# Rounding of expert weight pieces moved from GpSimd to ScalarE in the random-feature stage of a graph transformer kernel

## The chip, the core and the metric

The kernel runs on one core of a Trainium2 chip. The metric is the device time of one execution in microseconds, as the median of several runs. Engines are called by their short names: PE (TensorE), DVE (VectorE), ACT (ScalarE), POOL (GpSimd) and SP (SyncE). PEld is PE's weight load, SPq and ACTq are DMA issues of SP and ACT.

## What is computed

The reference is a two-layer graph transformer on 1250 nodes of width 1024. The change touches only the stage of the second layer that computes attention with random features, and what is done beside it:

```python
def _kernel_features(x, random_matrix):
    x_proj = jnp.einsum('bhsd,dm->bhsm', x, random_matrix)
    return (jax.nn.elu(x_proj) + 1.0) * INV_SQRT_M
q = (x @ Wq + bq).reshape(B, S, H, hd).transpose(0, 2, 1, 3)      # H=16, hd=64, M=256
k = (x @ Wk + bk).reshape(B, S, H, hd).transpose(0, 2, 1, 3)
q_prime, k_prime = _kernel_features(q, random_matrix), _kernel_features(k, random_matrix)
kv = jnp.einsum('bhsm,bhsd->bhmd', k_prime, v)
out = jnp.einsum('bhsm,bhmd->bhsd', q_prime, kv) / normalizer
...
# later, mixture of 8 experts: silu(x @ Wg) * (x @ Wu) @ Wd for the two best experts of a node
```

## The kernel before

Products of fp32 matrices are made of three passes (`mm3`, lines 76 to 78): each operand is split into a high half, which is the value rounded to fp32r, and a low half, which is the value minus the high half. One "gemm step" is three such matmuls of 128x128 by 128x418.

`feature_attention` (line 1783) works on eight pairs of heads, p = 0 to 7. A pair has a **K part**: for ten tiles of tokens, j = 0 to 9, PE projects the keys on the random matrix (line 1975), ACT makes relu and exp of them (`relu_exp`, lines 2004 and 2006, two instructions of 128x512), DVE adds the two to the features (line 2078), and PE multiplies them with the values (`kv_product`, line 1940). Projection j waits for the features of tile j-2. Then ACT copies the sum out of PSUM (line 2024, after `kv_used`), PE turns it (`turn_sums`, line 1949), DVE builds a table. Then comes the **Q part**: for twelve pieces of queries, x = 0 to 11, taken two at a time, PE projects (line 1994), ACT makes relu and exp of 128x418, DVE the features (line 2098), PE the output (`out_product`, line 1957) and DVE divides by the norm. PE fills its time in both parts with gemm steps: 16 in the K part finish the queries of this pair (chunks 6p+4 and 6p+5, the last four steps of them behind `kv_product` 9, two on each side of `turn_sums`), and 32 in the Q part make the keys and queries of the next pair.

Beside this a **stream of turns** runs through the buffer `raw`, which has two slots. A pair has 11 turns: turn 0 is `item0` (key weights of the next pair), turns 1 to 4 are the pieces u0 to u3 of the experts' weights, turn 5 is `item1` (query weights of the next pair), turns 6 to 10 are the pieces u4 to u8. u8 has 384 columns, all others 1024. SP loads a turn into its slot (line 1853) when the turn two before it is split; POOL rounds it into the high half (`tensor_copy`, line 1892) and subtracts (line 1894, which signals `split`); SP stores both halves of a piece to `moe_hi` and `moe_lo` (lines 1858 and 1859). A pair's stores stand in SP's queue ahead of the load two turns later. After each piece `beside(pool, n)` makes POOL issue an indirect DMA that adds 125 edge counts into memory (line 219), one after the other: each waits for the one before to land. There is one of these per piece, two behind u8 of the first four pairs. `item0` of a pair waits for the chunk 6p+2, `item1` for the chunk 6p+5; PE's first gemm step on `item0`'s weights waits for its split. All engines' programs are in-order queues, and their order is fixed by the loops.

Of the kernel before, what the change touches and what calls it, by code (L numbers as in the profile page):

```python
# [7 lines left out]
F32, F32R, I32, BF16 = mybir.dt.float32, mybir.dt.float32r, mybir.dt.int32, mybir.dt.bfloat16  # L8
ALU, ACT, AX = mybir.AluOpType, mybir.ActivationFunctionType, mybir.AxisListType
# [49 lines left out]
MOE_PIECES = tuple((e, lo, min(ITEM, WPE - lo)) for e in range(NEXP) for lo in range(0, WPE, ITEM))  # L59
# [21 lines left out]
def gps_kernel(nc, a, out):  # L81
    ctx, main = ExitStack(), ExitStack()

    def sb(name, shape, dt):
        return main.enter_context(nc.sbuf_tensor(name, shape, dt))
# [9 lines left out]
    def sem(name):  # L95
        phase_sems.append(nc.alloc_semaphore(name))
        return phase_sems[-1]
# [11 lines left out]
    with ctx, main:  # L109
# [4 lines left out]
        raw = sb("raw", [P, 2, ITEM], F32)  # L114
        wh = sb("wh", [P, 4, ITEM], F32R)
        wl = sb("wl", [P, 4, ITEM], F32R)
# [1666 lines left out]
        def feature_attention(beside):  # L1783
# [4 lines left out]
            name = "fa"  # L1788
# [11 lines left out]
            raw_in = [sem(f"{name}_raw{s}") for s in range(2)]  # L1800
            PARTS = len(MOE_PIECES) // KT
# [3 lines left out]
            def turn_of(n):  # L1805
                u = n % PARTS
                return n // PARTS * TURNS + (1 + u if u < Q_TURN - 1 else 2 + u)

            m_out = [sem(f"{name}_moe_stored{s}") for s in range(2)]
            rounded = sem(name + "_high_half")  # L1810
            m_high, m_low = [wh[:, 2 + s, :] for s in range(2)], [wl[:, 2 + s, :] for s in range(2)]
            stored = [sem(f"{name}_stored{s}") for s in range(2)]
            rm_in, split, chunk_done, chunk_out = (sem(name + x) for x in ("_rm_in", "_split", "_chunk_done", "_chunk_evicted"))
# [18 lines left out]
            def k_bank(w, j):  # L1832
                b = (1, 3)[j % 2]
                return ps[0:w, b:b + 2, 0:M]
# [4 lines left out]
            def k_ex(w, j):  # L1839
                return halves_of(ex, w, j)  # L1840

            def q_bank(x):

                return (5, 0)[x % 2]

            with nc.Block(name) as block:
# [38 lines left out]
                @block.gpsimd  # L1885
                def _(pool):
                    carried["next"] = 2

                    def halve(at, high, low):
                        size = high.shape[-1]  # L1890
                        pool.wait_ge(raw_in[at % 2], 16 * (at // 2 + 1))
                        pool.tensor_copy(high, raw[:, at % 2, 0:size]).then_inc(rounded, 1)  # L1892
                        pool.wait_ge(rounded, at + 1)
                        pool.tensor_tensor(low, raw[:, at % 2, 0:size], high.bitcast(F32), ALU.subtract).then_inc(split, 1)  # L1894

                    def halve_item(p, q):
                        at, size = TURNS * p + (Q_TURN if q else 0), ITEM if p < KT - 1 else 5 * P
                        pool.wait_ge(chunk_done, CHUNKS * p + 3 * q + 3)
                        halve(at, wh[:, q, 0:size], wl[:, q, 0:size])

                    pool.sem_inc(split, 2)
                    for p in range(KT):
                        halve_item(p, 0)
                        for u in range(PARTS):
                            n = PARTS * p + u
                            if u == Q_TURN - 1:
                                halve_item(p, 1)
                            if n >= 2:
                                pool.wait_ge(m_out[n % 2], 32 * (n // 2))
                            size = MOE_PIECES[n][2]  # L1910
                            halve(turn_of(n), m_high[n % 2][:, 0:size], m_low[n % 2][:, 0:size])
                            beside(pool, n)
                    pool.wait_ge(c_added, 16 * ET)

# [86 lines left out]
                @block.scalar  # L2001
                def _(act):
                    def relu_exp(dst, src, count):
                        act.activation(dst, src, ACT.Relu, scale=-1.0).then_inc(relued, 1)  # L2004
                        act.wait_ge(relued, count)
                        act.activation(dst, dst, ACT.Exp, scale=-1.0).then_inc(exped, 1)  # L2006

                    def store(p):
                        act.wait_ge(att, p * 3 + 3)
                        act.dma_start(att_s[p], tmp[:, 2 + p % 2, :]).then_inc(stored[p % 2], 16)  # L2010

                    for p in range(KT):
                        for j in range(TT):
                            w = TOKS[j]
                            if j >= 3:
                                act.wait_ge(kfeat, p * TT + j - 2)
                            elif p:
                                act.wait_ge(qfeat, p * PIECES - 2 + j)
                            act.wait_ge(kproj, p * TT + j + 1)
                            relu_exp(k_ex(w, j), k_bank(w, j), p * ACTS + j + 1)  # L2020
                            if p and j == 3:
                                store(p - 1)
                        act.wait_ge(kv_used, p * TT + TT)
                        act.copy(kv_rows, ps[0:VW, 0, 0:2 * M]).then_inc(kv_moved, 1)
                        for x in range(PIECES):
                            if x < 3:
                                act.wait_ge(kfeat, p * TT + TT)
                            else:
                                act.wait_ge(qfeat, p * PIECES + x - 2)
                            act.wait_ge(qproj, p * PIECES + x + 1)  # L2030
                            relu_exp(ex[:, x % 3, 0:CH], ps[:, q_bank(x), 0:CH], p * ACTS + TT + x + 1)
                    store(KT - 1)
                    for s in range(2):
                        act.wait_ge(stored[s], 16 * (KT // 2))
# [568 lines left out]
        with_scratch("vh", lambda: node_major(counts_beside("vh"), layernorm("ln2", unsummed=(KT - 1,))))  # L2603
        end_phase()
        with_scratch("fa", lambda: feature_attention(counts_beside("fa")), 5674)
        end_phase()
        with_two_more_tiles("gcn", lambda: product("gcn", h_s, None, k_tiles=TT, per=5 * P, parts=2, load=x2_s, fetch=4, fetch_from=att_s, following=a["l1_o"], prep=FromCounts("gcn_prep")))
# [94 lines left out]
```

## Time and profile before

| what | us |
|---|---|
| median of 3 runs before | 2627.73 (2623.73 to 2631.27) |
| the profiled execution | 2637.68 |
| its span in the profile | 2635.9 |
| random-feature stage, first key projection to the last DVE operation | 1319.3 to 1839.2 |
| PE busy over the span | 2193.5 (83%) |
| ACT busy over the span | 572.6 (22%) |
| POOL busy over the span | 1219.9 (46%) |

Times in the trace are counted from the span's start. A row of the timeline has the start, the duration, the engine, the line, the operation and its operands; in brackets the idle time of the engine ahead of it and what ended it. A pair of heads takes 63.7 us in the middle of the stage (first key projections of two successive pairs at 1445.87 and 1509.59).

### The profile page before, as it was taken

The page shows a single profiled execution, that of the slowest core. Times are in us where ns is not written, and L with a number is a line of the kernel's source. Part 1 is how long each engine was busy: PE and PEld are TensorE (multiplying, and loading weights), DVE is VectorE, ACT ScalarE, POOL GpSimd, SP SyncE. Part 2 cuts the span into 40 slices and gives each one's busy share as a digit, 9 for nine tenths or more (in the row PEclk, how much of TensorE's full clock was granted, in tenths as well). Part 3 has the DMA queues.
Part 4 walks back from the last instruction along what each step waited for, and adds up shares of the span by engine and source line. Part 5 has one row for each costly group of instructions (what it writes and reads, how often), then busy time and mean ns, then how long its engine had stood idle before and what let it go on. Part 6 is the DMA issues. An engine that isn't in the chain of part 4 may idle for free. (4 is left out here: it accounts for less than half of the span.)

```text
span 2635.9 us, 32081 instructions
## 1 busy us (share of the span) xinstructions
PE 2193.5 (83%) x12447; PEld 1937.4 (74%) x12447; DVE 1128.2 (43%) x1551; ACT 572.6 (22%) x920; POOL 1219.9 (46%) x715
## 2 busy tenths in 40 slices
PE   4999879777387565899999999996798983799997
PEld 4988868577387554899966666662798983789896
DVE  7676847654334594422145555554403104111111
ACT  4212223310010212100043333332101021112221
POOL 2187868433333364544378888887223100111111
PEclk9999989888688676899999999997899965899999
DMA  6654556597654201432166667776612149487963
GB/s 234 240 113 102 106 150 158 65 175 108 144 117 77 64 1 40 139 76 57 27 217 225 221 222 224 239 235 210 248 43 97 57 142 384 128 282 253 317 205 55
DMA packets 253528, 408.35 MB, mean 155 GB/s; under 512 B 145864, under 2 KB 170207, under 8 KB 247011
## 3 DMA queue, kind: packets, MB, share of 16 engines
q1 hardware_dynamic: 80556, 280.01, 30.7%
q0 software_dynamic: 148512, 58.56, 15.0%
q10 hardware_dynamic: 24342, 68.19, 8.4%
q8 instruction: 77, 1.26, 0.2%
q14 instruction: 41, 0.33, 0.0%
HBM read 252.26 MB, written 153.74 MB: 154 GB/s over the span
## 5 line engine op out<-in xcount | busy, mean ns | idle before, releaser
L76 PE MATMUL ps<-rh,wh 128*128 128x418 f32 x1344 | 505.4, 376 | 116.5 <-DVE rl L1470 75.5
L219 POOL DMA_INDIRECT cnt_flat<-edge_counts x160 | 325.6, 2035 | 373.8 <-DMA cnt_flat<-edge_counts 323.4
L77 PE MATMUL ps<-rl,wh 128*128 128x418 f32 x1344 | 482.4, 359 | 0.0
L78 PE MATMUL ps<-rh,wl 128*128 128x418 f32 x1344 | 481.4, 358 | 0.0
L76 PE MATMUL ps<-wh,rh 128*128 128x256 f32 x1280 | 370.0, 289 | 45.8 <-DVE xres L802 23.7
L211 POOL DMA_INDIRECT w_flat<-edge_weights x160 | 336.2, 2101 | 143.7 <-issue 59.0
L76 PEld LDWEIGHTS ps<-rh,wh 128*128 128x128 f32 x1344 | 260.1, 194 | 172.4 <-issue 122.5
L77 PE MATMUL ps<-wl,rh 128*128 128x256 f32 x1280 | 367.2, 287 | 0.0
L78 PE MATMUL ps<-wh,rl 128*128 128x256 f32 x1280 | 367.1, 287 | 0.0
L76 PEld LDWEIGHTS ps<-wh,rh 128*128 128x128 f32 x1280 | 248.8, 194 | 49.0 <-DVE xres L802 25.3
L77 PEld LDWEIGHTS ps<-rl,wh 128*128 128x128 f32 x1344 | 261.1, 194 | 7.3 <-issue 3.6
L78 PEld LDWEIGHTS ps<-rh,wl 128*128 128x128 f32 x1344 | 259.9, 193 | 3.6
L77 PEld LDWEIGHTS ps<-wl,rh 128*128 128x128 f32 x1280 | 248.7, 194 | 0.0
L78 PEld LDWEIGHTS ps<-wh,rl 128*128 128x128 f32 x1280 | 248.3, 194 | 0.0
L1894 POOL TENSOR_TENSOR wl<-raw,wh 128x1024 fp32r<-128x1024 f32 (+2 forms) x88 | 195.8, 2225 | 7.5
L2438 POOL DMA_INDIRECT slot_x<-xn_tok,route_ints x27 | 26.3, 975 | 338.6 <-POOLq L102 166.8
L2004 ACT ACTIVATE fa_scratch<-ps 128x418 f32<-128x418 f32 (+2 forms) x176 | 96.9, 551 | 336.4 <-PE ps L1994 175.0
L76 PE MATMUL ps<-expert_high,slot_x_high 128*128 x432 | 142.8, 331 | 14.3 <-SPq L2431 10.1
L1892 POOL CAST wh<-raw 128x1024 fp32r<-128x1024 f32 (+2 forms) x88 | 141.6, 1609 | 27.8 <-PE ps L78 25.4
L77 PE MATMUL ps<-expert_low,slot_x_high 128*128 x432 | 139.9, 324 | 0.0
L78 PE MATMUL ps<-expert_high,slot_x_low 128*128 x432 | 139.9, 324 | 0.0
L2098 DVE SCALAR_TENSOR_TENSOR fa_scratch<-ps,fa_scratch 128x418 f32<-128x418 f32 x96 | 57.0, 594 | 120.9 <-ACT fa_scratch L2006 119.9
(341 smaller groups left out, 3451.3 us busy)
## 6 DMA issues: line engine op xcount, KB each, us to landing
raw<-moe SPq DMA_DIRECT2D x64, 512.0 KB, 5.2
moe_hi<-wh SPq DMA_DIRECT2D x64, 512.0 KB, 2.6
moe_lo<-wl SPq DMA_DIRECT2D x64, 512.0 KB, 4.1
expert_high<-moe_hi SPq DMA_DIRECT2D x16, 1376.0 KB, 14.6
expert_low<-moe_lo SPq DMA_DIRECT2D x16, 1376.0 KB, 18.6
w_flat<-small_rows POOLq DMA_DIRECT2D x4, 4096.0 KB, 26.7
raw<-w_flat POOLq DMA_DIRECT2D x24, 512.0 KB, 5.7
expert_high<-moe_hi SPq DMA_DIRECT2D x8, 1536.0 KB, 25.0
```

The lines of the kernel that those rows point to most:

```text
L76: pe.matmul(out, lh, rh, start=first, stop=False)
L77: pe.matmul(out, lh, rl, start=False, stop=False)
L78: return pe.matmul(out, ll, rh, start=False, stop=last)
L211: pool.indirect_dma_start(out=w_flat[c][:, :], out_offset=bass.IndirectOffsetOnAxis(ap=self.w_index[:, t:t + 1], axis=0), in_=self.weight[ ...
L219: pool.indirect_dma_start(out=cnt_flat[:, :], out_offset=bass.IndirectOffsetOnAxis(ap=self.c_index[:, t:t + 1], axis=0), in_=self.count[:, ...
L1892: pool.tensor_copy(high, raw[:, at % 2, 0:size]).then_inc(rounded, 1)
L1894: pool.tensor_tensor(low, raw[:, at % 2, 0:size], high.bitcast(F32), ALU.subtract).then_inc(split, 1)
L2004: act.activation(dst, src, ACT.Relu, scale=-1.0).then_inc(relued, 1)
L2098: dve.scalar_tensor_tensor(qf[:, x % 4, :], ps[:, q_bank(x), 0:CH], 0.0, ex[:, x % 3, 0:CH], ALU.max, ALU.add).then_inc(qfeat, 1)
L2438: pool.indirect_dma_start(out=slot_x[:, t % 2, :], out_offset=None, in_=xn_tok[:, :], in_offset=bass.IndirectOffsetOnAxis(ap=to.slot_token ...
```

## The change

ACT gets a function `round_piece(n)` that makes the high half of an expert piece. It is called at nine fixed places of each pair: behind `relu_exp` of the key tiles j = 1, 3, 5, 7, 9 for u0 to u4, and behind `relu_exp` of the query pieces x = 1, 4, 7, 10 for u5 to u8. It waits for the load of the piece and for the stores that last used the slot of the high half. POOL no longer rounds the pieces; it waits for ACT's `piece_rounded` and makes the subtraction. The two items of each pair stay with POOL as they were. Loads, stores and count additions are the same and stand in the same order.

```diff
-            rounded = sem(name + "_high_half")
+            rounded, piece_rounded = sem(name + "_high_half"), sem(name + "_moe_piece_rounded")
+            ROUND_AFTER_K, ROUND_AFTER_Q = (1, 3, 5, 7, 9), (1, 4, 7, 10)
...
-                            size = MOE_PIECES[n][2]
-                            halve(turn_of(n), m_high[n % 2][:, 0:size], m_low[n % 2][:, 0:size])
+                            size, at = MOE_PIECES[n][2], turn_of(n)
+                            pool.wait_ge(piece_rounded, n + 1)
+                            pool.tensor_tensor(m_low[n % 2][:, 0:size], raw[:, at % 2, 0:size],
+                                               m_high[n % 2][:, 0:size].bitcast(F32), ALU.subtract).then_inc(split, 1)
                             beside(pool, n)
...
+                    def round_piece(n):
+                        size, at = MOE_PIECES[n][2], turn_of(n)
+                        act.wait_ge(raw_in[at % 2], 16 * (at // 2 + 1))
+                        if n >= 2:
+                            act.wait_ge(m_out[n % 2], 32 * (n // 2))
+                        act.copy(m_high[n % 2][:, 0:size], raw[:, at % 2, 0:size]).then_inc(piece_rounded, 1)
...
+                            if j in ROUND_AFTER_K:
+                                round_piece(PARTS * p + ROUND_AFTER_K.index(j))
...
+                            if x in ROUND_AFTER_Q:
+                                round_piece(PARTS * p + len(ROUND_AFTER_K) + ROUND_AFTER_Q.index(x))
```

ACT's queue at the end of a K part and the start of the Q part, in the kernel before (`fa_scratch<-ps` is relu, `fa_scratch<-fa_scratch` is exp, the COPY of 65x512 takes the K part's sum out of PSUM):

```order
573 L2004 ACTIVATE fa_scratch<-ps 128x512
574 L2006 ACTIVATE fa_scratch<-fa_scratch 128x512
575 L2004 ACTIVATE fa_scratch<-ps 128x512
576 L2006 ACTIVATE fa_scratch<-fa_scratch 128x512
577 L2004 ACTIVATE fa_scratch<-ps 98x512
578 L2006 ACTIVATE fa_scratch<-fa_scratch 98x512
579 L2024 COPY fa_scratch<-ps 65x512
580 L2004 ACTIVATE fa_scratch<-ps 128x418
581 L2006 ACTIVATE fa_scratch<-fa_scratch 128x418
```

The same place of the same pair in the changed kernel (the three CASTs are the pieces u3, u4 and u5):

```order
577 L2020 CAST wh<-raw 128x1024
578 L2007 ACTIVATE fa_scratch<-ps 128x512
579 L2009 ACTIVATE fa_scratch<-fa_scratch 128x512
580 L2007 ACTIVATE fa_scratch<-ps 98x512
581 L2009 ACTIVATE fa_scratch<-fa_scratch 98x512
582 L2020 CAST wh<-raw 128x1024
583 L2036 COPY fa_scratch<-ps 65x512
584 L2007 ACTIVATE fa_scratch<-ps 128x418
585 L2009 ACTIVATE fa_scratch<-fa_scratch 128x418
586 L2007 ACTIVATE fa_scratch<-ps 128x418
587 L2009 ACTIVATE fa_scratch<-fa_scratch 128x418
588 L2020 CAST wh<-raw 128x1024
```

The cast of u4 now stands in ACT's queue between the exp of the last key tile and the copy that PE's `turn_sums` waits for.

POOL's queue at the pieces around a pair's `item1`, before:

```order
150 L1892 CAST wh<-raw 128x1024
151 L1894 TENSOR_TENSOR wl<-raw,wh 128x1024
152 L219 DMA cnt_flat<-edge_counts 1605248x1
153 L1892 CAST wh<-raw 128x1024
154 L1894 TENSOR_TENSOR wl<-raw,wh 128x1024
155 L1892 CAST wh<-raw 128x1024
156 L1894 TENSOR_TENSOR wl<-raw,wh 128x1024
157 L219 DMA cnt_flat<-edge_counts 1605248x1
```

and in the changed kernel:

```order
138 L1913 TENSOR_TENSOR wl<-raw,wh 128x1024
139 L219 DMA cnt_flat<-edge_counts 1605248x1
140 L1893 CAST wh<-raw 128x1024
141 L1895 TENSOR_TENSOR wl<-raw,wh 128x1024
142 L1913 TENSOR_TENSOR wl<-raw,wh 128x1024
143 L219 DMA cnt_flat<-edge_counts 1605248x1
```

The pieces' casts are gone from POOL's queue, those of the items remain, and the count additions stand where they stood.

## Rows read from the trace of the kernel before

**Rows 1.** Busy time by stretch: pair 2, and the last Q part.

```profile
core 0: us, PE busy (x) PEld busy (x) DVE busy (x) ACT busy (x) POOL busy (x), PEclk, DMA share, GB/s
1450.00:1515.00 65.00, 61.11 (x278) 40.42 (x277) 34.62 (x50) 25.09 (x45) 53.97 (x32) 1.00 0.69 221
1775.00:1840.00 65.00, 43.91 (x133) 17.72 (x133) 29.51 (x41) 21.35 (x39) 53.00 (x32) 0.75 0.69 222
```

**Rows 2.** Timeline of pair 2, K part: projection 0, ACT at the five places, copy.

```profile
1445.87 0.70 PE L1975 MATMUL ps<-small_rows,tmp 64*128 64x256 f32 x4
...
1452.71 0.63 ACT L2006 ACTIVATE fa_scratch<-fa_scratch 128x512 f32<-128x512 f32 x1
...
1457.82 0.63 ACT L2006 ACTIVATE fa_scratch<-fa_scratch 128x512 f32<-128x512 f32 x1
...
1462.35 0.63 ACT L2006 ACTIVATE fa_scratch<-fa_scratch 128x512 f32<-128x512 f32 x1
...
1466.28 0.63 ACT L2006 ACTIVATE fa_scratch<-fa_scratch 128x512 f32<-128x512 f32 x1
...
1467.91 0.60 ACT L2004 ACTIVATE fa_scratch<-ps 128x512 f32<-128x512 f32 x1 [1.00 <-PE ps L1975]
...
1470.18 0.63 ACT L2006 ACTIVATE fa_scratch<-fa_scratch 98x512 f32<-98x512 f32 x1
...
1472.77 0.59 ACT L2024 COPY fa_scratch<-ps 65x512 f32<-65x512 f32 x1 [1.96 <-PE ps L1940]
...
1475.23 0.30 PEld L1994 LDWEIGHTS ps<-tmp,small_rows 64*128 64x128 f32 x4 [0.28 <-issue]
```

**Rows 3.** Timeline of pair 2, POOL: split of item0 and u0, cast of u4.

```profile
1453.44 1.86 POOL L1892 CAST wh<-raw 128x1024 fp32r<-128x1024 f32 x1
...
1457.70 1.04 POOL L1892 CAST wh<-raw 128x1024 fp32r<-128x1024 f32 x1
1458.82 2.37 POOL L1894 TENSOR_TENSOR wl<-raw,wh 128x1024 fp32r<-128x1024 f32 x1
...
1486.99 1.03 POOL L1892 CAST wh<-raw 128x1024 fp32r<-128x1024 f32 x1
```

**Rows 4.** Timeline of pair 2, SP's load issue behind the split of u0.

```profile
1462.06 0.79 SPq L1853 DMA_DIRECT2D raw<-moe  x1
```

**Rows 5.** Groups by shape over the span: a cast of the same operands on ACT.

```profile
L1772 ACT CAST wh<-raw 128x1024 fp32r<-128x1024 f32 x14 | 14.0, 1045 | 184.5 <-PE ps L78 157.6 <-issue 27.0
```

**Rows 6.** Line 1853, all 88 loads: time from issue to landing.

```profile
DMA to landing us min/median/max: 3.4/5.2/7.2
```

**Rows 7.** Line 1853, the one load at 1318.40, issued with no store ahead of it.

```profile
DMA to landing us min/median/max: 3.5/3.5/3.5
```

**Rows 8.** Line 219 in the stage: landing of the count additions.

```profile
DMA to landing us min/median/max: 3.5/5.5/8.1
```

**Rows 9.** Timeline on PE behind an idle time of 5.36 us, in a later stage.

```profile
2015.26 0.69 PE L76 MATMUL ps<-rh,wh 128*128 128x418 f32 x1 [5.36 <-DVE rl L1470]
...
2019.54 0.35 PE L76 MATMUL ps<-rh,wh 128*128 128x418 f32 x1
```

**Rows 10.** Busy time by stretch, columns as in rows 1, behind that idle time.

```profile
2016.00:2020.00 4.00, 4.00 (x14) 3.84 (x14) 3.70 (x3) 1.99 (x2) 2.69 (x2) 0.56 0.98 317
```

**Rows 11.** Timeline of pair 2, Q part: pieces 2 to 5, and exp of piece 10.

```profile
1482.22 0.52 ACT L2004 ACTIVATE fa_scratch<-ps 128x418 f32<-128x418 f32 x1 [3.82 <-PE ps L1994]
...
1484.36 0.59 DVE L2098 SCALAR_TENSOR_TENSOR fa_scratch<-ps,fa_scratch 128x418 f32<-128x418 f32 x1 [0.40 <-ACT fa_scratch L2006]
...
1485.61 1.57 PE L1957 MATMUL ps<-fa_scratch 128*128 128x418 f32 x4
...
1489.72 0.55 ACT L2006 ACTIVATE fa_scratch<-fa_scratch 128x418 f32<-128x418 f32 x1
...
1491.26 0.59 DVE L2098 SCALAR_TENSOR_TENSOR fa_scratch<-ps,fa_scratch 128x418 f32<-128x418 f32 x1
...
1505.66 0.56 ACT L2006 ACTIVATE fa_scratch<-fa_scratch 128x418 f32<-128x418 f32 x1
```

More of the change, by code:

```diff
@@ L1887, in _, with halve @@
                     carried["next"] = 2
-                    def halve(at, high, low):
+                    def halve(at, high, low, item):
                         size = high.shape[-1]
@@ L1892, in halve @@
                         pool.tensor_copy(high, raw[:, at % 2, 0:size]).then_inc(rounded, 1)
-                        pool.wait_ge(rounded, at + 1)
+                        pool.wait_ge(rounded, item + 1)
                         pool.tensor_tensor(low, raw[:, at % 2, 0:size], high.bitcast(F32), ALU.subtract).then_inc(split, 1)
@@ L1898, in halve_item @@
                         pool.wait_ge(chunk_done, CHUNKS * p + 3 * q + 3)
-                        halve(at, wh[:, q, 0:size], wl[:, q, 0:size])
+                        halve(at, wh[:, q, 0:size], wl[:, q, 0:size], 2 * p + q)
                     pool.sem_inc(split, 2)
```

## The prediction

> **What bounds the kernel now.** I read the busy time by stretch first. In a middle pair of heads PE is busy for 61.11 of 65 us at full clock, ACT for 25.09, POOL for 53.97 [rows 1]. So until the last pair PE's work sets the pace of the stage (63.7 us a pair), and POOL, which is to be relieved, has waits of its own and sets nothing: its cast of u4 runs at 1486.99 [rows 3], long behind the K part in which ACT is to make it. In the last pair there are no gemm steps left; its Q part is a chain PE, ACT, DVE, PE at a partly lowered clock (0.75 in the mean) [rows 1]. The second view is the timeline of pair 2, which gives the moments at which ACT comes by the nine places. The third is the loads: how long from a split to the next raw data in the same slot.
>
> Every time below with a plus is counted from the pair's first key projection, 1445.87 [rows 2].
>
> **What is removed.** 72 casts of POOL, 1.04 us each when nothing lies over them [rows 3], some 70 us in all (64 full and 8 small ones). They lie beside PE's work. I cost them at nothing: PE has 61 of 65 us without them, and at the stage's end it is DVE's last division that comes last (1839.2), not POOL.
>
> **What is added, as busy time.** ACT takes a cast of the same operands in 1045 ns [rows 5]. Before the even tiles j = 2 to 8 ACT waits 1 us (1.00 at 1467.91, j = 8; the four are alike or longer [rows 2]), and before query pieces x = 2 and 8 some 3.8 us (3.82 at x = 2 [rows 11]). The casts behind j = 1, 3, 5, 7, 9 and x = 1, 7 fit there if their data is there. The one behind x = 4 delays the exp of x = 5, which ended at 1489.72 + 0.55 = 1490.27, by 1.05 to 1491.32; DVE comes to these features only at 1491.26, since it makes two norms first [rows 11]. So 0.1 us. Behind x = 10 two divisions of DVE stand in the same way. Busy time alone costs 0 to 0.3 us a pair.
>
> **What is added, as waits.** This is the large term. ACT now waits in its queue for the load of each piece, and a load is issued only when the turn two before is split. Follow the slots through the K part:
>
> - ACT comes by at the ends of the exps: +7.5 (u0), +12.6 (u1), +17.1 (u2), +21.0 (u3), +24.9 (u4); behind them the copy of the K sum starts at +26.9 and the first query projection at +29.4 [rows 2].
> - One step of a slot is: split ends at 1461.19, the load is issued at 1462.06, so 0.85 us later, behind the two stores [rows 3, 4]; it lands 5.2 us later in the median [rows 6], 3.5 where no store is ahead [rows 7]; cast 1.05 [rows 5]; subtraction 2.37 [rows 3]. That is 9.5 us a step, for every second turn.
> - Item0 can be split only behind u8 of the pair before, cast behind x = 10, some 3.4 us before this pair begins (that exp ended at 1506.2, and the next pair began at 1509.6 [rows 11]), and behind its count addition: with one addition item0's split ends at about +3, with two (each lands after 5.5 us [rows 8]) at about +9. In pair 2 before, its cast began only at +7.6 [rows 3].
> - u1 is therefore loaded at +3 to +9 and lands by +7 to +14. ACT is at +12.6. Cast and subtraction end at +16 to +17.
> - u3 is loaded 0.85 later, lands at +22.1 to +22.9, ACT has been there since +21.0: it waits 1 to 2 us. Its split ends at +25.5 to +26.4, and up to a microsecond later where POOL is held by a count addition (each waits for the one before, 5.5 us [rows 8], while the places are 4 to 5 us apart).
> - u4's load must wait for that: issued at +26.4 to +28.3, landed at +31.6 to +33.5, cast until +32.6 to +34.6. Behind this cast in ACT's queue stands the copy, which was at +26.9. PE waits for the copy in `turn_sums`; behind that stand the last two gemm steps and the whole Q part.
>
> So each K part becomes longer by 5.7 to 7.7 us; I take 7.0. Eight pairs: **56 us**. Nothing gives it back, since PE's 61 us of work still stand in the same order. The ends for the range: all landings at 3.5 give 3 us a pair, 24 in all; all at the 7.2 of the slowest load [rows 6] give 10.6 a pair, 85.
>
> Then u5. Item1 waits for the chunk that ends with the K part (+29.4 and the shift), POOL needs 1.04 + 0.1 + 2.37 = 3.5 us, the load, with no store ahead, 3.5, the cast 1.05: 8.1 us behind that chunk. The relu of x = 2 was 7.0 behind it (1475.2 to 1482.22 [rows 2, 11]): ACT is late by 1.1 to 2. The features of x = 3 were ready at 1484.95 and PE came to their product, the second half of a group of 1.57 us from 1485.61, at about 1486.3 [rows 11]: 1.3 us of cover. What is left is 0 to 0.7 a pair; I take **2 us** in all.
>
> **PE's clock.** PE now stands idle for 6 to 7 us in each K part, after nothing of the kind in the stage (granted clock 1.00 [rows 1]). In a later stage, behind an idle time of 5.36 us, PE's matmuls started at half speed, and the full clock was back at 2019.54, 4.3 us after the first; in the four microseconds from 2016 the granted clock was 0.56 [rows 9, 10]. A stretch of 4.3 us at 1.2 instead of 2.4 GHz loses about 2 us. Seven pairs have PE's full work behind that gap: **14 us** (0 to 24, by 0 and 3.4 a pair).
> The Trainium skill, TensorE: Matmul & The Clock Gate, section "HAM oscillation — how this bites in real kernels", describes the same in a kernel that waited for a transfer before each tile: the clock falls in every wait and every tile starts cold. By that rule, with which the trace agrees in the stretch just named, the 14 us belong in the sum (72 rather than 58).
>
> **The sum.** 56 + 2 + 14 = 72 us on the profiled execution's 2637.68, so 2710; it lies 9.95 above the median of the runs, 2627.73, which gives 2700 for the median after.
>
> **Rivals.**
> - *Ring late, clock unharmed* (15%): the gap is cut by some work or falls so that the clock stays up. 58 us: 2686.
> - *Loads land early* (12%): POOL's casts no longer stretch the turns and a load lands at 3.5 to 4.5 us as it does alone [rows 7]. For it: only three transfers of 512 KB a turn. Against it: the median of 5.2 with DMA engines at 0.69 [rows 1], and the stage asks for its loads more densely in the K part. 24 to 35 us and a part of the clock's: 2662.
> - *It spreads* (10%): the late K part also delays the next pair's item0, count additions bunch at 8.1 us [rows 8], or ACT's late relu of x = 2 shows in full. 12 to 14 us a pair: 2730.
> - *Not slower* (4%): u4's data lies in its slot by +24.9, because POOL without casts runs a whole part ahead. Then every cast sits in idle time of ACT, PE keeps its 63.7 us a pair, and the time is 2628. It would decide in favour of this if item0 of each pair were split by about -5 and u1 did not wait for ACT's place at +12.6; it does, and two slot steps of 9.5 us from there end behind +31. A gain of more than the bound has no mechanism but the last pair's tail; 1 of the 4%.
>
> **How the numbers follow.** My forecast (72 us, ring and clock) has 59%. The range of 8 in 10 takes in it, the rival without the clock, and the near parts of the two beside them, 37 to 100 us above before: 2665 to 2728. What a measurement of this kernel can tell from no change is about 0.3%, 8 us: faster 0.01, the same 0.03, slower 0.96.
>
> **What the profile after would show.** If right: ACT's waits gain DMA `raw` ahead of the casts, the longest (5 us or more) at u4, one per pair, a short one at u3 and a few at u5; the copy starts at about +34; the first query projection at +36 to +37; the Q part stays at about 34 us; PE waits for the copy once a pair, with clock marks below 1 behind it; POOL waits for ACT, not the reverse. A pair takes 71 to 73 us. If the K part is unchanged and pairs take 63.7, the ring is wrong; if the pairs grow in the Q part, the cover at x = 5 and 11 is; if the clock stays at 1.00, the 14 us fall.

## The result, and the profile after

| | before | after |
|---|---|---|
| time, median, us | 2629.5 (4 runs, 2623.73 to 2631.64) | 2726.01 (4 runs, 2717.38 to 2734.34) |
| ratio, 95% interval | | 1.037 [1.0323, 1.0417] |
| profiled execution, its own time, us | 2637.68 | 2734.34 |
| random-feature stage, first key projection to last DVE operation, us | 519.9 | 611.5 |
| mean K part of a pair, us | 29.3 | 39.8 |
| mean Q part, pairs 0 to 6, us | 34.3 | 35.4 |

The change costs 96.5 us in the medians and 96.7 between the two profiled executions, of which 91.5 lie in the stage that was changed. The profiled execution after also came to this stage 6.5 us later than the one before; nothing that the change touches stands ahead of it, and the executions of the same kernel differ by that much.

The page after, busy time by engine:

```profile
PE 2223.4 (81%) x12447; PEld 1954.0 (72%) x12447; DVE 1125.5 (41%) x1551; ACT 635.7 (23%) x992; POOL 1149.2 (42%) x643
```

ACT has 63 us more than before and POOL 71 us less: the casts did go over. PE has 30 us more for the same 12447 matmuls, so its matmuls took longer; the windows below show the lowered clock. The waits of the stage after the change (engine, line, what it waited for, then us in total, times, longest):

```profile
ACT wh L2020 <- DMA raw<-moe: 108.7, 34, 8.5
POOL wl L1913 <- ACT wh L2020: 102.3, 44, 8.2
...
PE ps L1952 <- ACT fa_scratch L2036: 43.2, 8, 7.0
```

The first line is new: ACT stands 108.7 us in front of casts whose data has not landed. The last is its echo: PE at `turn_sums` (L1952) waits for ACT's copy (L2036), once a pair.

The timeline of pair 3 after, from its first key projection at 1551.71. It answers to [rows 2 to 4, 11]:

```profile
1559.10 1.03 ACT L2020 CAST wh<-raw 128x1024 fp32r<-128x1024 f32 x1
...
1563.78 0.78 SPq L1854 DMA_DIRECT2D raw<-moe  x1
...
1564.18 1.03 ACT L2020 CAST wh<-raw 128x1024 fp32r<-128x1024 f32 x1
...
1571.07 1.04 ACT L2020 CAST wh<-raw 128x1024 fp32r<-128x1024 f32 x1 [2.27 <-DMA raw<-moe]
...
1574.11 1.97 PE L1943 MATMUL ps<-fa_scratch,xres 128*65 128x256 f32 x4 [2.76 <-DVE fa_scratch L2092]
...
1574.94 1.04 ACT L2020 CAST wh<-raw 128x1024 fp32r<-128x1024 f32 x1 [0.52 <-DMA raw<-moe]
...
1576.29 1.98 POOL L219 DMA_INDIRECT cnt_flat<-edge_counts  x1 [0.19 <-issue]
...
1577.53 3.13 POOL L1913 TENSOR_TENSOR wl<-raw,wh 128x1024 fp32r<-128x1024 f32 x1
...
1581.52 0.91 SPq L1854 DMA_DIRECT2D raw<-moe  x1
...
1587.21 1.04 ACT L2020 CAST wh<-raw 128x1024 fp32r<-128x1024 f32 x1 [5.60 <-DMA raw<-moe]
1588.16 0.57 ACT L2036 COPY fa_scratch<-ps 65x512 f32<-65x512 f32 x1
...
1588.78 0.70 PE L1952 MATMUL ps<-cst,fa_scratch 65*128 65x65 f32 x4 [4.12 <-ACT fa_scratch L2036]
...
1598.87 1.04 ACT L2020 CAST wh<-raw 128x1024 fp32r<-128x1024 f32 x1 [3.31 <-DMA raw<-moe]
```

Read the casts of ACT: u0 and u1 find their data, u2 waits 2.27 us, u3 0.52, u4 5.60, and u5 3.31. The load of u4 (1581.52) is issued 0.86 us behind the end of u3's subtraction (1577.53 + 3.13 = 1580.66) and ACT could cast it 5.69 us later. The copy stands right behind that cast, at +36.45 instead of +26.9, and PE's `turn_sums` right behind the copy.

The same in windows (columns as in rows 1; the first is the K part to the copy, then copy to first query projection, then the Q part), and below them a stretch of the same K part behind the wait for u2:

```profile
1551.71:1588.16 36.45, 27.99 (x123) 16.41 (x122) 13.16 (x17) 16.98 (x26) 23.20 (x12) 0.89 0.70 222
1588.16:1591.60 3.44, 2.82 (x10) 2.26 (x10) 0.88 (x4) 0.57 (x2) 0.00 (x0) 0.50 0.00 0
1591.60:1627.15 35.55, 35.37 (x145) 24.11 (x144) 19.34 (x26) 15.46 (x28) 23.43 (x12) 0.97 0.60 193
...
1574.10:1580.10 6.00, 5.99 (x16) 2.42 (x16) 1.38 (x2) 2.59 (x4) 5.81 (x3) 0.50 0.63 197
```

The granted clock is 0.50, the lower of TensorE's two levels (1.2 GHz), in the 3.44 us behind the copy, which took 2.46 before. And it had already fallen once in the same K part, behind the wait for u2: two groups of L1943 took 1.97 us there where their like took 1.02 to 1.11.

**Where the 92 us lie.** From the first key projection to pair 7's first query projection, the trace splits into three sums:

| us | before | after | difference |
|---|---|---|---|
| key projection to copy, 8 pairs | 214.3 | 291.2 | +76.8 |
| copy to first query projection, 8 pairs | 19.7 | 27.6 | +7.8 |
| first query projection to next pair, 7 pairs | 240.4 | 247.9 | +7.4 |

The differences are taken before rounding. I call these K sum, C sum and Q sum below, and give each kernel's difference to before in this order.

### The profile page after: what moved, and what is told of

It reads as the page before. It is cut to its first block and busy times, and to the rows that moved or that the text cites. A ratio compares the mean times of both kernels' runs of the same rounds, so it can differ in the third digit from the quotient of the medians.

```text
span 2732.6 us, 32151 instructions
## 1 busy us (share of the span) xinstructions
PE 2223.4 (81%) x12447; PEld 1954.0 (72%) x12447; DVE 1125.5 (41%) x1551; ACT 635.7 (23%) x992; POOL 1149.2 (42%) x643
## 5 line engine op out<-in xcount | busy, mean ns | idle before, releaser
L76 PE MATMUL ps<-rh,wh 128*128 128x418 f32 x1344 | 511.8, 381 | 117.5 <-DVE rl L1470 75.4
L1913 POOL TENSOR_TENSOR wl<-raw,wh 128x1024 fp32r<-128x1024 f32 (+1 forms) x72 | 171.9, 2388 | 102.3 <-ACT wh L2020 102.3
L1943 PE MATMUL ps<-fa_scratch,xres 128*65 128x256 f32 (+1 forms) x320 | 90.8, 409 | 33.5 <-DVE fa_scratch L2092 33.4
L2092 DVE SCALAR_TENSOR_TENSOR fa_scratch<-ps,fa_scratch 128x512 f32<-128x512 f32 x80 | 55.2, 690 | 132.7 <-ACT fa_scratch L2009 131.0
```

The source lines that it names most:

```text
L76: pe.matmul(out, lh, rh, start=first, stop=False)
L1913: pool.tensor_tensor(m_low[n % 2][:, 0:size], raw[:, at % 2, 0:size], m_high[n % 2][:, 0:size].bitcast(F32), ALU.subtract).then_inc(split, 1)
L1943: last = pe.matmul(ps[0:VW, 0, M * h:M * h + M], v4[0:w, j, 2 * p + h, :], kf[0:w, j % 3, M * h:M * h + M], start=(j == 0 and h == 0), sto ...
L2092: dve.scalar_tensor_tensor(halves_of(kf, w, j), k_bank(w, j), 0.0, k_ex(w, j), ALU.max, ALU.add).then_inc(kfeat, 1)
```

## The experiments

Theory 1 is the prediction's: the casts as work are free, the cost is that ACT waits, in order, for data which comes late through the two slots of `raw` (the ring), with the copy behind it. Theory 2 is that the casts themselves are dear: they push exps and relus and so PE. Each run has its own comparison with the kernel before, on the same chip. The median of before was 2642.49 us beside idle_casts, u4_on_pool, late_places and load_first, 2638.01 beside q_only, warm_after, att_late and no_counts, and 2620.47 beside k_only, q_only_late and late_att_late; so ratios are compared, and not times.

### The casts' work without their waits: idle_casts

To the kernel before, ACT gets casts of scratch data at the nine places, slightly longer than the real ones (1.32 us at a full place in the trace, against 1.04); POOL keeps the real ones.

```diff
+                    def idle_cast(n):
+                        for _ in range(4 if MOE_PIECES[n][2] == ITEM else 2):
...
+                            act.copy(spare_cast, rh[:, 0, 0:142].bitcast(F32)).then_inc(done, 1)
...
+                            if j in (1, 3, 5, 7, 9):
+                                idle_cast(PARTS * p + j // 2)
...
+                            if x in (1, 4, 7, 10):
+                                idle_cast(PARTS * p + 5 + x // 3)
```

> The kernel before, with casts added to ACT's queue at the nine places of every pair that wait for nothing: four casts of 128x142 (two at u8's place) from a tile that is resident, into scratch that nobody reads, about 1.1 us a place. POOL keeps its own casts. This measures ACT's busy time at those places without any wait for data. Theory 1 (ACT's waits for the loads are the cost, as forecast): 0 to +6 us against the kernel before, since the places lie in idle time of ACT or under DVE's norms. Theory 2 (the casts themselves lengthen the chain PE, ACT, DVE, PE): 72 times 1 us and more, +70 to +95 us.

Measured: 2646.55 us, ratio 1.0012 [0.9984, 1.0039]. K, C and Q sums +0.5, 0.0, +2.5. Theory 2 falls. ACT has room for the casts; what it has no room for is waiting.

### u4 back on POOL: u4_on_pool

```diff
+            ON_ACT = (0, 1, 2, 3, 5, 6, 7, 8)
...
+                            if u in ON_ACT:
+                                pool.wait_ge(piece_rounded, len(ON_ACT) * p + ON_ACT.index(u) + 1)
+                            else:
+                                pool.wait_ge(raw_in[at % 2], 16 * (at // 2 + 1))
...
+                                pool.tensor_copy(m_high[n % 2][:, 0:size], raw[:, at % 2, 0:size]).then_inc(rounded, 1)
```

> The changed kernel, but u4 is rounded by POOL as before; the eight other pieces stay with ACT at their places. Theory 1 (the chain of slot steps u0/u1, u3, u4, and in ACT's queue u4's cast ahead of the copy of the K sum): the waits at u4, 55 us in the changed kernel, go, and with them most of PE's idle time and of the lowered clock behind it; what stays are the waits at u2, u3 and u5: +20 to +40 us against the kernel before, K part 31 to 34 us instead of 40. Theory 2: one of nine casts less, so 10 us less than the changed kernel, about +86.

Measured: 2680.39 us, 1.0156 [1.0112, 1.02]. K, C and Q sums +31.2, 0.0, +4.8. One cast of nine taken off ACT gives back 56 of the 92 us, and the C sum, where the clock was low, returns to 19.7. But the K part is still 3.9 us too long a pair. The remaining waits in front of casts are 63.0 us (25 waits, the longest 5.7).

So u4 is the largest single place, and there is a second one within the K part.

### The same casts, placed later: late_places

```diff
-            ROUND_AFTER_K, ROUND_AFTER_Q = (1, 3, 5, 7, 9), (1, 4, 7, 10)
+            ROUND_AFTER_K, ROUND_AFTER_Q = (1, 4, 7, 9), (3, 5, 7, 9, 11)
```

> The changed kernel with the nine places moved: behind key tiles 1, 4, 7, 9 (u0 to u3) and query pieces 3, 5, 7, 9, 11 (u4 to u8), so that two successive pieces of one slot lie 9 us or more apart. As many casts as in the changed kernel. Theory 1: waits of ACT for raw fall from 109 us to under 25, the K part goes back to about 30 us, +4 to +20 us against the kernel before. Theory 2: no difference from the changed kernel, about +95.

Measured: 2651.14 us, 1.0037 [1.0014, 1.006]. K, C and Q sums +6.8, +0.1, +0.3. All 72 casts are on ACT and the loss is 8 to 9 us. The waits of the stage show why:

```profile
ACT wh L2020 <- DMA raw<-moe: 8.5, 8, 2.3
```

8.5 us instead of 108.7. What the nine fixed places cost is their positions, not their number. All eight waits that are left lie in pairs 1 to 4, which are the pairs behind a u8 with two count additions, and the longest of each is at u1 (1.05 to 2.33 us); that the second addition causes them is likely, but no run took it alone.

### Loads issued ahead of the stores: load_first

SP issues a load first and then the stores, one turn further back, so that a load has no store ahead of it.

```diff
+                    for t in range(TURNS * KT + 2):
...
+                            load(t, a["moe"][e, :, lo:lo + size], size)
...
+                        if t - 2 in piece_at:
+                            store(piece_at[t - 2])
```

> The changed kernel with SP issuing the load of a slot ahead of the two stores of the piece just split, where before the change and after it the stores came first. A step of a slot becomes shorter by the 0.85 us of issue and by 1 to 2 us of landing (5.3 with stores ahead, 3.5 without). Two such steps lie in front of u4. Theory 1: 4 to 6 us a pair less, 30 to 50 us less than the changed kernel, +45 to +65 against the kernel before. Theory 2: no difference from the changed kernel.

Measured: 2739.73 us, 1.0361 [1.0318, 1.0404]. K, C and Q sums +83.1, +7.9, +10.1: no gain over the change itself, and the expectation is missed. The waits moved instead of going:

```profile
POOL cnt_flat L219 <- DMA cnt_flat<-edge_counts: 107.6, 37, 7.7
...
ACT wh L2015 <- DMA raw<-moe: 78.9, 20, 8.6
...
ACT wh L2015 <- DMA moe_lo<-wl: 35.3, 16, 4.8
```

Waits for `raw` fell by 30 us, and 35.3 us in front of the same casts are now for the store of the low half. The slots of the halves are a second ring of two: delay a store to favour a load, and the cast two pieces on waits for the store. POOL waits 31 us more for its count additions too (76.7 us after the change).

### Only the Q part's casts: q_only

```diff
-            ON_ACT = (0, 1, 2, 3, 5, 6, 7, 8)
+            ON_ACT = (5, 6, 7, 8)
```

> The changed kernel, but ACT rounds only the four pieces of the Q part (u5 to u8, behind x = 1, 4, 7, 10); u0 to u4 are rounded by POOL as before. The K part then has no added work or wait on ACT. Theory 1: the K part stays at 29.4 us and the cost is what u5 waits for beyond its cover and the slightly later relus of x = 5 and 11: +3 to +15 us against the kernel before. Theory 2, in the form that is left after the idle casts (any wait of ACT for a load goes to the end in full, wherever it stands): four of nine, +40 us.

Measured: 2662.15 us, 1.0092 [1.0061, 1.0124]. K, C and Q sums 0.0, +0.1, +28.4. I had expected 3 to 15 us. POOL, which casts u0 to u4 here, is later at `item1`, whose split must end before u5 is loaded. Pair 2, whose key projection is at 1450.67:

```profile
1487.46 2.39 POOL L1899 TENSOR_TENSOR wl<-raw,wh 128x1024 fp32r<-128x1024 f32 x1
...
1489.88 0.33 SPq L1855 DMA_DIRECT2D raw<-moe  x1
...
1493.46 1.04 ACT L2034 CAST wh<-raw 128x1024 fp32r<-128x1024 f32 x1 [10.24 <-DMA raw<-moe]
```

The split ends at +39.2, u5 lands 3.6 us after its issue, and ACT, come by for x = 1, has waited 10.24 us. The eight waits at u5, of this kind, are all of this kernel's waits for `raw` (52.3 us). PE's clock fell behind the longer ones too (0.92 to 0.96 over the Q parts of pairs 1 to 4), so the 28.4 us hold a share of the clock. A place that was good enough beside a fast POOL is 10 us early beside a slow one.

### The same with later places: q_only_late

```diff
-            ROUND_AFTER_K, ROUND_AFTER_Q = (1, 3, 5, 7, 9), (1, 4, 7, 10)
+            ROUND_AFTER_K, ROUND_AFTER_Q = (1, 3, 5, 7, 9), (5, 7, 9, 11)
```

> As the run with u5 to u8 on ACT and u0 to u4 on POOL, with its places moved from x = 1, 4, 7, 10 to x = 5, 7, 9, 11. There the K part stood at 29.4 us and the Q part grew from 34.3 to 40 us, all of it at u5, which ACT waited for up to 10.2 us behind x = 1: POOL had come to item1 only 39 us into the pair, and u5 landed at +42.7. Behind x = 5 ACT is at +44. If that lag of POOL is the cause, the waits go: 0 to +6 us against the kernel before. If it is the casts in the Q part themselves, +25 us as there.

Measured: 2621.24 us, 1.0008 [0.9982, 1.0034]. K, C and Q sums 0.0, 0.0, +1.0: nearly all of the 28 us were the places. The waits did not go, as I had expected; 24.2 us of them are left (14 waits, the longest 3.0), but at these places they cost PE 1.0 us. So a wait of ACT is not a cost by itself. It is one where it holds up what PE needs next.

### Only the K part's casts: k_only

```diff
-            ON_ACT = (5, 6, 7, 8)
+            ON_ACT = (0, 1, 2, 3, 4)
```

> The changed kernel, but ACT rounds only u0 to u4 (behind j = 1, 3, 5, 7, 9); u5 to u8 are rounded by POOL. The two slot steps in front of u4 are as in the changed kernel, and POOL's longer turns in the Q part make the next item0 and u1 no earlier. Theory 1: the K part stays at 38 to 41 us, the Q part goes back to about 34.4: +75 to +92 us against the kernel before. If each wait counted by the number of casts (five of nine): +53.

Measured: 2708.18 us, 1.0338 [1.0299, 1.0377]. K, C and Q sums +69.2, +7.9, +10.4. The five K places carry 87.5 of the 92 us by themselves. The expectation has the K part right (38.9 us), but not the Q part: it took 35.8 us in the mean and did not go back to 34.4, although ACT casts nothing there. The window of pair 2's Q part, columns as above:

```profile
1484.18:1520.10 35.92, 35.81 (x145) 24.52 (x144) 19.34 (x26) 12.22 (x24) 28.55 (x17) 0.95 0.66 208
```

The Q parts before ran at 1.00 and took 34.35 us. Here the granted clock is 0.95 or 0.96 in each of the seven, and the timeline shows no wait of PE in any of them. So the 18.3 us of the C and Q sums are here the lowered clock behind the wait for the copy, without any cast or wait at u5 to u8.

### PE kept busy in the gap: warm_after

30 matmuls whose result is not used stand ahead of PE's wait for the copy.

```diff
+                        pe.wait_ge(chunk_out, CHUNKS * p + 5)
+                        for _ in range(30):
+                            pe.matmul(ps[:, 6, 0:CH], rh[:, 0, 0:P], rl[:, 0, 0:CH], start=True, stop=True)
                         pe.wait_ge(kv_moved, p + 1)
```

> The changed kernel with 30 extra matmuls of 128x418 a pair (5.7 us at full clock, result unused) that PE makes ahead of its wait for the copy of the K sum, where it is idle for 5 to 8 us. It measures the price of the lowered clock behind that gap. Theory with the clock term: the granted clock stays at 1.00 behind the copy and 10 to 16 us of the changed kernel's time go (it lost 7.9 us between copy and first query projection and 7.4 us in the Q parts against the kernel before): about +80 against the kernel before. Without a clock term: no difference from the changed kernel within its noise, about +95.

Measured: 2713.05 us, 1.0296 [1.0262, 1.0329]. K, C and Q sums +77.3, +3.7, +3.0. The K sum stays (ACT's wait for u4 in pair 2 is 7.72 us, 7.20 in the change), C and Q fall by 8.6 us of their excess of 15.3. The window from copy to first query projection in pair 2, columns as above:

```profile
1495.67:1497.88 2.21, 1.67 (x11) 1.30 (x10) 0.88 (x4) 0.58 (x2) 0.00 (x0) 1.00 0.00 0
```

2.21 us at clock 1.00, against 3.44 at 0.50 in pair 3 of the change. In pairs 3, 4 and 7 the added matmuls ran past the copy and gave back what they saved (3.8 to 4.1 us from copy to projection). So at least 8.6 us of the 15.3 are PE's clock.

### ACT's own store moved to the Q part: att_late

```diff
-                            if p and j == 3:
-                                store(p - 1)
...
+                            if p and x == 5:
+                                store(p - 1)
```

> The changed kernel with ACT's store of the pair before (627 KB to memory) issued behind x = 5 of the Q part instead of behind j = 3 of the K part. In the changed kernel u2's load, issued at +12 to +13, takes 7.3 to 8.8 us to land, against 5.3 for the others, and ACT waits 2.1 to 4.0 us for it. If the store is what it shares the DMA engines with: that landing falls to 5.5, ACT's wait at u2 to under 1 us, the K part shrinks by 1 to 3 us, 8 to 20 us less than the changed kernel. If the three transfers of the slots alone make it late: no difference.

Measured: 2715.57 us, 1.0299 [1.0273, 1.0325]. K, C and Q sums +62.5, +7.9, +8.5: the K sum is 14.3 us shorter than with the store at j = 3. The load of u2 is in flight together with that store. How long the loads issued about +12 took to land, first pair 3 of the change, and in the next fence pair 3 of att_late:

```profile
DMA to landing us min/median/max: 7.3/7.3/7.3
```

```profile
DMA to landing us min/median/max: 5.6/5.6/5.6
```

In pairs 1 to 7 that load took 7.3 to 8.8 us in the change and 5.3 to 6.4 here, and ACT's mean wait for u2 fell from 2.87 to 0.74 us.

### No count additions: no_counts

The 76 count additions of the stage are left out, so this kernel does less than the reference asks.

```diff
-                        "fa": ([1] * 8 + [2]) * 4 + [1] * 36}
+                        "fa": [0] * 72}
```

> The changed kernel without the 76 count additions of this stage (they are left out, so the sums of the graph product behind it are not complete). It tells what of the slot steps is POOL waiting for the addition before. Theory 1 without a share of the additions: the same as the changed kernel. With them (a subtraction behind an addition starts 1 to 2 us late and takes 3.13 instead of 2.37 us, and item0 of a pair waits behind two of them): one to four us a pair, 10 to 30 us less than the changed kernel. The K part would still be 34 to 37 us, since the two slot steps in front of u4 remain.

Measured: 2699.62 us, 1.0244 [1.0215, 1.0272]. K, C and Q sums +55.7, +5.1, +8.6: 21.2 us of the K sum go (291.2 to 270.0). In the mean of pairs 1 to 7, POOL's subtraction of u3 starts 0.15 us behind ACT's cast instead of 1.50 and takes 2.35 instead of 3.14. The other 55.7 us stay with no addition in the stage: they belong to the ring.

### Late places and the late store: late_att_late

The edits of late_places and att_late together.

> Both mends together: the nine places behind j = 1, 4, 7, 9 and x = 3, 5, 7, 9, 11, and the store of the pair before issued behind x = 5. The late places alone left 8.5 us of waits for raw in the K part and gave +7.2 us from the first key projection to the last query projection's start. Theory 1: the waits go nearly all, the stage is within 3 us of the kernel before and not shorter, since PE is its bound: ratio 0.999 to 1.003. A gain beyond that would mean that POOL's casts had cost something beside PE's work.

Measured: 2627.54 us, 1.002 [0.9997, 1.0042]. K, C and Q sums +7.3, +0.1, +0.3. The ratio lies in the expected range, but the rest of the expectation is missed: the waits for `raw` did not go (9.1 us, as against 8.5), and the three sums are 7.7 us above before, not 3. So ACT's store is not what late_places still waits for. The two versions with late places can't be told apart (1.0037 and 1.002, with intervals that overlap), and no version with all pieces on ACT beat the kernel before. That fits PE's 61 us of work in 63.7 us [rows 1], which stand in all of them.

## Why the prediction was right, and where it was not

The sign and the cause hold, and 2726 lies in the range (2665 to 2728), near its upper end. The predicted 2700 was 26 us short; 20.8 of them are one term of the sum, the ring's. The rest lies outside the three sums (92.1 us between them, 96.5 in the medians) and in the median of before, 1.8 us higher beside the changed kernel than in the runs shown at first.

**Casts as work, 0 to 0.3 us a pair.** idle_casts: +3.1 us over the eight pairs, 0.4 a pair, nearly all in the Q part. Slightly over, with idle casts that are slightly longer than the real ones, and harmless.

**The ring at u4, 56 us.** The mechanism is as written: cast, split, load, cast of u4, copy, `turn_sums`, and u4_on_pool shows that without this one cast the C sum is whole and 45.6 of the K sum's 76.8 us are gone. The size is the term that failed: 76.8 instead of 56. I walked the same chain in the trace after, as means of pairs 1 to 7, each from the pair's first key projection:

| step | predicted | after | att_late | no_counts |
|---|---|---|---|---|
| ACT's wait for u2, us | none | 2.87 | 0.74 | 1.92 |
| cast of u3 starts | +22.1 to +22.9 | +23.9 | +22.6 | +23.0 |
| end of the cast to start of the subtraction, us | 0 (up to 1 where an addition holds POOL) | 1.50 | 0.89 | 0.15 |
| subtraction, us | 2.37 | 3.14 | 3.14 | 2.35 |
| load of u4 issued | +26.4 to +28.3 | +30.4 | +28.6 | +27.4 |
| issue to cast, us | 5.2 | 5.5 | 5.3 | 5.7 |
| copy | +33.9 | +36.9 | +34.8 | +34.1 |

Three steps of the walk failed. First, it had no wait at u2; every load was priced at the median landing of 5.2 us [rows 6] although ACT's own store goes out at j = 3, beside those of u2 and u3 (7.3 to 8.8 and 5.6 to 7.0 us). Second, POOL is not free when ACT's cast ends: count additions lie in between, for longer than the up to 1 us allowed. Third, the subtraction was priced at 2.37 us [rows 3]; where it starts while the addition's own 2 us on POOL are still running, it takes 3.1. The walk's upper end also has a slip: a u1 that lands at +14 is split at +17.4 (14 + 1.05 + 2.37), not +17, and u4's cast then ends at +35.0, not +34.6. Pair 0 is the natural check: ACT did not wait for its u2, and its copy came at +33.0, which is 6.9 us later than before (+26.1) and so what was forecast (7.0). att_late removes the first of the three and no_counts the other two; they move the copy by 2.1 and 2.8 us a pair, towards the +33.9. They were not tried together, so whether the two add up is open.

**The u5 wait, 2 us.** ACT waits 2.5 to 3.9 us there in each pair, in time in which it was idle before (3.82 at x = 2 [rows 11]). The relu of x = 2 starts 8.1 to 8.6 us behind the first query projection in pairs 0 to 6, against 7.0 before: 1.1 to 1.6 us late, inside the 1.1 to 2 that I worked out. What of it reached PE no run took alone. But the timeline of the change shows a single wait of PE in its seven Q parts (0.36 us), and k_only, without the wait for u5, has a larger Q sum (+10.4) than the change (+7.4), so it is small, as forecast. The cover (the time by which PE comes later anyway) took it. q_only showed what this place costs where the cover is too small: 28.4 us.

**PE's clock, 14 us.** C and Q sums grew by 15.3; with idle_casts' 2.6 off, 12.7 remain for the clock and u5 together, and warm_after gives 8.6 of them back. k_only has 18.3 us in the two sums with no cast in the Q part, so the clock may well be all of the 15.3. The size of the term (14) was fair. Its place was too narrow. I had one gap in mind, behind the copy, but the clock fell also behind the wait for u2 in pairs 1 to 5. By windows from +20 to +28 of each pair the granted clock was 1.00, 0.61, 0.79, 0.61, 0.80, 0.79, 1.00, 1.00, and 1.00 in all eight pairs of att_late. That second fall appears not to lengthen the pair by itself, since ACT waits for u4's load behind it in any case; no run took it alone.
The Trainium skill, TensorE: Matmul & The Clock Gate, section "HAM oscillation — how this bites in real kernels", says that an engine which waits for a transfer before each tile starts each one cold. The trace agrees behind the wait for the copy (0.50 in seven pairs and 0.60 in pair 5, in the window from copy to first query projection; 1.00 in seven pairs of warm_after, where the wait was filled with matmuls, and 0.84 in pair 6). Behind the wait for u2, which pairs 1 to 7 have, it agrees in five of seven: in pairs 6 and 7 PE stood for 2.6 us and the clock stayed at 1.00.

**The signs.** Longest wait at u4, a short one at u3 (0.5 to 1.0 us instead of 1 to 2), one at u5, PE waiting for the copy once a pair with the clock low, POOL waiting for ACT: all seen. The times were too early: the copy was to be at about +34 and the first query projection at +36 to +37; they came at +33.0 to +38.6 and +36.5 to +42.1. The Q part took 35.4 us instead of about 34. Pairs were to take 71 to 73 us; they took 72.2 (the first) and 74.9 to 77.9. Missing from the list was the wait at u2 (2.1 to 4.0 us in pairs 1 to 7).

**The rivals.** Loads landing early: no, ACT's cast of u4 was 5.5 us behind its issue. Clock unharmed: no. Not slower: no; it is nearly what happens when the places are later (late_places, q_only_late). "It spreads" gave the nearest time, 2730, and one of its three mechanisms took part: without the count additions 21.2 us of the K sum go (no_counts). A late `item0` added little (ACT waited 0.2 to 1.1 us for u1, in pairs 1, 2 and 4 only), and the late relu of x = 2 did not show. The wait at u2 beside ACT's store (14.3 us of the K sum by att_late) was in no rival.

## What to carry to other kernels

Moving work to an idle engine moves its waits too. Ask for every moved instruction not only whether the engine has time at that place, but whether the data is there at that moment, and what stands behind it in that queue; here the same 72 casts cost 3.7% at one set of places and 0.4% at another. When a chain runs through a ring of two slots, price each hop under the load that is on it at that point (the store that goes out beside it, the addition ahead of it), not by the median over the kernel. And a wait of some 5 us ahead of PE costs more than itself: PE came back at half its clock here, which added up to 15.3 us to the 76.8 of the K parts.

## What I had not expected of the hardware

- A load of 512 KB landed after 3.5 us with no store ahead [rows 7], after 5.3 in the median of the loads after the change, and after 7.3 in pair 3 beside the store that ACT issues at j = 3, 5.6 there without it. The slowest of all loads of the change took 8.8.
- POOL's subtraction of 128x1024 takes 2.33 to 2.41 us where it starts behind the end of the indirect DMA's own record on POOL (some 2 us), or with none ahead. The 16 of u2 and u3, which start 1.2 us behind the start of that record (1576.29 and 1577.53 above), took 3.12 to 3.17. Both kinds stand right behind an indirect DMA in POOL's queue, so it is the overlap that goes with the longer time; without additions in the stage all those of u3 took 2.34 to 2.36.
- PE's clock fell behind a short wait in the middle of a K part whose mean is 0.89: 2.76 us without a matmul, after 9 us in which PE was busy throughout, and the six microseconds that follow ran at 0.50. Behind 2.62 us in pair 6 it stayed at 1.00, and in k_only it fell behind 2.36 us (pair 2).
- Favouring loads over stores in one queue gained nothing here (load_first), as the stores feed a ring of their own.
